# A fused graph-network kernel: the order in which TensorE takes early weight chunks and ring chunks in the third unit

## The edit

The third unit takes pre[0] to pre[2] for n = 0 to 2, then the four chunks that are in the ring for n = 3 to 6, then the remaining six early places for n = 7 to 12, and the ring again for n = 13 to 15. The rows of weights that are loaded into each place, and the counts of s_wused for which the refill of the ring, the gathers into slots 4 to 7 of Gq and the first logit products in RL wait, follow the new order. EARLY_AT lists the n of the nine early places: 0, 1, 2, 7, 8, 9, 10, 11, 12.

```diff
--- before.py
+++ after.py
@@ -54,6 +54,8 @@
 
 PRE_HEAD = 5
 PRE = PRE_HEAD + 4
+RING_FROM = 3
+EARLY_AT = list(range(RING_FROM)) + list(range(RING_FROM + WSLOTS, PRE + WSLOTS))
 TOPS = SPLIT + HH - PRE + PLAIN
 CHUNKS = TOPS + 2 * KC
 PACE = [2, 1, 2, 1, 2] * 3 + [1, 1, 1, 2, 1]
@@ -88,12 +90,17 @@
 assert ROW_SLOT + NT <= NP
 
 
+def order_of(q):
+
+    if q < SPLIT:
+        return q
+    return q + RING_FROM if q < SPLIT + WSLOTS else q + PRE
+
+
 def uses_before(q):
 
     gone = q - WSLOTS
-    if gone < SPLIT:
-        return gone + 1
-    return gone + PRE + 1 if gone < TOPS else TOPS + PRE + (gone - TOPS) // 2 + 1
+    return order_of(gone) + 1 if gone < TOPS else TOPS + PRE + (gone - TOPS) // 2 + 1
 
 
 def gnn_block(nc, x, edge_ids, edge_w, weights, bias_rows, w_a, b_a, l1_bias, out):
@@ -254,7 +261,7 @@
                 sp.dma_start(xs[:, t, :], by_tile(x)[:, t, :]).then_inc(s_x[t], 16)
 
             def load(q):
-                row = (q if q < SPLIT else q + PRE) * P
+                row = order_of(q) * P
                 sp.dma_start(W[:, q % WSLOTS, :], weights[row:row + P, :]).then_inc(s_w[q % WSLOTS], 16)
 
             sp.dma_start(ids[:, :, :], edge_ids).then_inc(s_ids, 16)
@@ -275,7 +282,8 @@
                     n = q // 2 - 2 if q < SPLIT else PRE_HEAD + q - SPLIT
                     if q >= SPLIT:
                         sp.wait_ge(s_wused, q - WSLOTS + 1)
-                    sp.dma_start(pre[n], weights[(SPLIT + n) * P:(SPLIT + n + 1) * P, :]).then_inc(s_pre[n], 16)
+                    row = (SPLIT + EARLY_AT[n]) * P
+                    sp.dma_start(pre[n], weights[row:row + P, :]).then_inc(s_pre[n], 16)
                 if q == 2 * WSLOTS:
                     sp.dma_start(wa[:, :], w_a.broadcast_to((P, D))).then_inc(s_wa, 16)
 
@@ -375,7 +383,7 @@
                 elif i == 0:
                     pool.wait_ge(s_tab[1], 32)
                 elif i >= WSLOTS:
-                    pool.wait_ge(s_wused, SPLIT + PRE_HEAD + i - WSLOTS + 1)
+                    pool.wait_ge(s_wused, SPLIT + EARLY_AT[PRE_HEAD + i - WSLOTS] + 1)
                 t = GATHERED[i]
                 if t == 1:
                     pool.wait_ge(s_tab[3], 16)
@@ -483,7 +491,7 @@
                 if half == 0 and n >= LRING:
                     act.wait_ge(s_placed, n - LRING + 1)
                 elif half == 0:
-                    act.wait_ge(s_wused, SPLIT + PRE_HEAD)
+                    act.wait_ge(s_wused, SPLIT + EARLY_AT[PRE_HEAD - 1] + 1)
                 return nc.scalar.activation(RL[:, n % LRING, half, :], ohs[:, (ENTRY[g] + i) % RING, :].bitcast(f32),
                                             ACT.Copy, scale=val[:, g % 2, i:i + 1])
 
@@ -950,12 +958,14 @@
             for c in range(2):
                 for k in range(KC):
                     n = c * KC + k
-                    q = SPLIT + n - PRE
-                    if n < PRE:
-                        pe.wait_ge(s_pre[n], 16)
+                    if n in EARLY_AT:
+                        early = EARLY_AT.index(n)
+                        pe.wait_ge(s_pre[early], 16)
+                        rows = pre[early]
                     else:
+                        q = SPLIT + n - (RING_FROM if n < RING_FROM + WSLOTS else PRE)
                         chunk_in(q)
-                    rows = pre[n] if n < PRE else W[:, q % WSLOTS, :]
+                        rows = W[:, q % WSLOTS, :]
                     for half in range(2):
                         last = nc.tensor.matmul(psG[:, half, :], hsT[:, c, k, :], rows[:, half * HALF:(half + 1) * HALF],
                                                 start=False, stop=c == 1 and k == KC - 1, skip_group_check=True)
```

## The computation

```python
h = max(layernorm(x), 0)
feat = concat([h[src], h[dst]], axis=1)              # 8448 x 2048
e = concat([relu(feat[:128] @ W_hh + b_hh),          # each W is 2048 x 1024
            relu(feat[128:768] @ W_oo + b_oo),
            relu(feat[768:] @ W_ho + b_ho)])
logit = e @ W_a + b_a
alpha = softmax of logit over the edges of one dst
z = segment_sum(alpha * h[src], dst)
nf2 = concat([h, z], axis=1)
x = x + concat([relu(nf2[:64] @ W_hn + b_hn), relu(nf2[64:] @ W_on + b_on)])
h = max(layernorm(x), 0)
W = zeros(1024, 1024).at[src, dst].add(edge_weight)
out = x + h @ W.T + bias
```

## The kernel as it stood

| | before |
|---|---|
| median of 3 runs (lowest to highest) | 336.26 us (335.31 to 337.56) |
| the profiled execution: its time, its span | 336.7 us, 334.9 us |
| PE busy | 308.0 us (92%) |
| DVE busy | 254.6 us (76%) |
| ACT busy | 177.0 us (53%) |
| POOL busy | 155.4 us (46%) |
| moved by DMA | 122.06 MB, mean 364 GB/s |
| chain that ended last: DMA, POOL, PE, DVE | 33%, 27%, 16%, 11% |

### Profiler output for the unedited kernel

One profiled execution on the slowest core, in us unless ns is written; L12 is line 12 of the kernel. 1 busy time (PEld: TensorE's weight loads), 2 busy tenths in 40 slices (PEclk: granted clock), 3 DMA queues, 4 the chain that ended last, 5 costly groups with the idle time before them and its releaser, 6 DMA issues.

```text
span 334.9 us, 4146 instructions
## 1 busy us (share of the span) xinstructions
PE 308.0 (92%) x1363; PEld 196.9 (59%) x1363; DVE 254.6 (76%) x433; ACT 177.0 (53%) x437; POOL 155.4 (46%) x148
## 2 busy tenths in 40 slices
PE   0899799999999999999999999969998979989995
PEld 0687588845667566557666665655753635533542
DVE  4646526546999999996788888499997979996344
ACT  3863333272367664778546667366544637662102
POOL 3100057405777777778557877368786300000000
PEclk9999899999999999999999999969999996999997
DMA  7999969997999999999999999999999999899303
GB/s 272 333 345 414 397 257 331 382 400 275 374 411 411 410 408 411 407 407 412 416 409 410 409 410 414 414 408 412 408 411 410 408 408 407 310 415 410 112 0 125
DMA packets 34425, 122.06 MB, mean 364 GB/s; under 512 B 4058, under 2 KB 4570, under 8 KB 34404
## 3 DMA queue, kind: packets, MB, share of 16 engines
q0 software_dynamic: 19008, 69.21, 52.7%
q1 hardware_dynamic: 14004, 47.34, 36.9%
q10 hardware_dynamic: 1392, 5.24, 3.9%
HBM read 115.49 MB, written 6.29 MB: 364 GB/s over the span
## 4 chain that ended last, share of the span: by engine, by line
DMA 33%; POOL 27%; PE 16%; DVE 11%; issue 9%; ACT 3%; ACTq 0%; DVEq 0%; POOLq 0%
DMA Gq<-q_ho,ids 24%; POOL Gq L382 15%; POOL Gp L368 11%; PE psG L849 7%; DMA W<-weights 5%; DMA q_ho<-T 3%; DVE Gp L667 3%; PE psG L1062 2%; DVE Wl L620 2%; DVE Gp L671 2%; PE psG L1057 1%; PE psG L1013 1%; DMA xs<-x 1%; PE psW L1051 1%; ACT Wh L412 1%
## 5 line engine op out<-in xcount | busy, mean ns | idle before, releaser
L667 DVE TENSOR_TENSOR Gp<-Gp,Gq 128x1024 f32<-128x1024 f32 x65 | 79.4, 1222 | 25.8 <-DMA Gq<-q_ho,ids 22.8
L382 POOL DMA_INDIRECT Gq<-q_ho,ids x60 | 72.2, 1203 | 48.2 <-DVE Gp L667 19.1
L368 POOL DMA_INDIRECT Gp<-p_ho,ids x60 | 66.2, 1104 | 48.1 <-DMA p_ho<-T 28.2
L991 PE MATMUL psG<-W,hT 128*128 128x512 f32 x192 | 86.4, 601 | 0.0
L671 DVE SCALAR_TENSOR_TENSOR Gp<-Gp,wa 128x1024 f32<-128x1024 f32 x65 | 79.0, 1216 | 0.3
L477 ACT ACTIVATE RW<-ohs,ewh 128x256 fp32r<-128x256 f32 x66 | 33.2, 503 | 59.4 <-DVE ohs L658 55.0
L991 PEld LDWEIGHTS psG<-W,hT 128*128 128x128 f32 x192 | 36.0, 193 | 40.0 <-issue 39.7
L899 PE MATMUL psW<-RW,ohd 128*128 128x256 f32 x264 | 45.0, 293 | 0.2
L899 PE MATMUL psA<-RL,ohd 128*128 128x256 f32 x240 | 37.2, 304 | 4.1 <-ACT RL L487 3.8
L899 PEld LDWEIGHTS psW<-RW,ohd 128*128 128x128 f32 x264 | 36.7, 191 | 3.6 <-issue 2.9
L899 PEld LDWEIGHTS psA<-RL,ohd 128*128 128x128 f32 x240 | 32.6, 203 | 8.3 <-ACT RL L487 7.3
(11 more groups left out here) (174 smaller groups left out, 355.8 us busy)
## 6 DMA issues: line engine op xcount, KB each, us to landing
W<-weights SPq DMA_DIRECT2D x63, 512.0 KB, 7.2
Gp<-weights SPq DMA_DIRECT2D x8, 512.0 KB, 10.4
Gq<-weights SPq DMA_DIRECT2D x4, 512.0 KB, 12.2
pre_f<-weights SPq DMA_DIRECT2D x3, 512.0 KB, 9.4
xs<-x SPq DMA_DIRECT2D x2, 512.0 KB, 3.8
h_rows<-h ACTq DMA_DIRECT2D x1, 1024.0 KB, 4.7
pre_l<-weights SPq DMA_DIRECT2D x2, 512.0 KB, 7.0
p_ho<-T ACTq DMA_DIRECT2D x2, 512.0 KB, 6.0
```

What stands on the lines that cost most here:

```text
L368: nc.gpsimd.indirect_dma_start(out=Gp[:, i % NP, :], out_offset=None, in_=p_oo if t <= OO_TILES else p_ho, in_offset=bass.IndirectOffsetOn ...
L382: nc.gpsimd.indirect_dma_start(out=Gq[:, i % NQ, :], out_offset=None, in_=q_oo if t <= OO_TILES else q_ho, in_offset=bass.IndirectOffsetOn ...
L667: nc.vector.tensor_tensor(Gp[:, i % NP, :], Gp[:, i % NP, :], Gq[:, i % NQ, :], ALU.add).then_inc(s_sum, 1)
L991: last = nc.tensor.matmul(psG[:, 2 * t + half, :], hT[:, k, t * P:(t + 1) * P], W[:, s, half * HALF:(half + 1) * HALF], start=u != 1 and k ...
```

## On the chip

The edit cost 1.8% of the run time.

The changed kernel took 342.64 us (median of 10, 340.94 to 347.07) against 337.04 us before in the same comparison: ratio 1.0179, 95% interval 1.0139 to 1.0218. It is slower by about 6.0 us (0.0179 x 337.04). The ratio leaves out executions in a slower state and so is not quite the quotient of the medians, which lie 5.6 us apart.

The account below looks back on a forecast made before the run. The prediction took DMA transfers to bound the kernel: 6.4 us idle instead of 2.0 adds 4.4 us, so 336.3 + 4.4 = 340.7 us, range 335.3 to 346.

Parts of the forecast that it names:

- The bound: Where the change acts, the 16 DMA engines are the limit; the end moves by the change in their idle time.
- What it takes away: At 78 to 86 us, ring refills issued at about 74 to 81 us fill 2.0 us of idle DMA time.
- What it adds: Gathers into four Gq slots wait for later chunks, moving everything behind the eighth gather from 88 to about 99.5 us.
- The sum: Between 78 and 98.5 us, 14.1 us of DMA work in 20.5 us leaves 6.4 us idle instead of 2.0.
- the term of 4.4 us: Net extra idle time of the DMA engines between 78 and 98.5 us, plus 4.4 us on 336.3 us.
- The way to the other side: Deep row buffers hide late gathers; filled hole (2.0 us) and removed chunk wait (0.3 us) alone count, giving 334.0 us.

## Afterwards

### Why the prediction was right in direction and size, and where a step was short

**The main cause.** The changed kernel is slower by 6.0 us because it holds GpSimd's queue of gathers for 13.3 us, in four waits (four gathers go into slots of Gq, the buffer of gathered rows, whose early weight chunks TensorE now takes later), at a time when few other transfers are queued, and the DMA engines, which bound the time, run empty. Their share between 78 and 110 us fell from 0.95 to 0.78, 5.4 us of transfer time that is not made good later, since they are full (1.03) from 110 to 260 us in both kernels. Two runs frame it: the same waits put into the kernel before, with its order of chunks kept, gave 342.06 us (ratio 1.0172), and the new order without these waits gave 333.21 us (0.9929).

**The bound: right.** The prediction took the DMA engines as the limit and counted idle time in them alone. Five kernels agree with that count, taken from the share between 78 and 110 us, within about 1 us: 5.4 us lost against 6.0 measured in the changed kernel, -2.2 against -2.4 with its four waits removed, 5.1 against 5.8 with these waits put into the kernel before, 0.0 against 0.1 with one long wait of GpSimd at 160 us in the kernel before, 0.7 against 1.7 with 2.1 MB less to load. By bytes moved in that stretch the changed kernel lost 7.6 us, so a fit to the single microsecond is in part luck. The trace alone could mislead here: the chain of waits after gives POOL 36% and DMA 11%, and from 99 us on it follows GpSimd's instructions one after the other. But with 2.1 MB less to load after the hold, the changed kernel took 338.28 us, 4.4 us less, and a hold of 14.19 us at 160 us, where transfers were queued, cost nothing (337.37 us, ratio 1.0002). GpSimd has little room left, however: from 78 us on its waits for VectorE fell from 24.5 us to 5.7. A lower clock of TensorE is not the cause: between 110 and 150 us the granted clock was 1.00 before and 0.96 after, but 0.92 in the faster kernel with fewer bytes.

**What it takes away: right.** The early refills of the ring (the four slots through which the other weight chunks come) were to fill the hole of 2.0 us at 78 to 86 us. They did (share 0.99 and more), and with the waits of the gathers removed that is worth 2.4 us. In the changed kernel it is worth nothing that can be measured: with the hold, the new order took 342.64 us and the old one 342.06 us. The refills then only move into the first hole what would otherwise have been transferred in the second: at 78 to 86, 86 to 98 and 98 to 110 us the share was 1.00, 0.59 and 0.83 with the new order, 0.71, 0.66 and 0.98 with the hold in the old order.

**What it adds: right in the mechanism, short in its length.** The gathers into slots 4 to 7 of Gq were to leave once the tenth to thirteenth chunk is done, the last at 98.5 us; they left at 90.69, 92.41, 96.23 and 99.36 us. The sum was drawn up to 98.5 us and gave 6.4 us of idle time instead of 2.0. Between 86 and 98 us 4.9 us were idle, 1.5 less than that. But the sum took the engines for full as soon as GpSimd was free, and they were not: at 98 to 102 us their share was still 0.56, at 102 to 106 us 0.91, another 2.1 us. Together 7.0 us, so the term of 4.4 us is 5.0 by these stretches, 5.4 by the single stretch from 78 to 110 us (both from rounded shares): two errors partly cancel. By bytes the term is 4.1 us up to 98 us and 3.4 us from 98 to 110 us. Either way the part after 98 us, which the sum put at nothing, is the step that was too small, and with it the forecast of 340.7 us against 342.64 us.

A gather's row is short in the trace (0.94 us) while its data come 5.1 us after issue at the earliest, in the kernel before. The Trainium skill says in "Perfetto Trace Analysis", section "DMA Instruction — SWDGE (GPSIMD)", that the shown end of such an instruction is the end of descriptor generation, not of the data's movement; the rows agree. So a queue that starts again at 99 us does not fill the DMA engines at 99 us. The gathers are only part of it: with the same waits in the old order the ninth gather left just 0.7 us sooner (99.95 against 100.67 us), yet the share from 98 to 110 us was 0.98, not 0.83. There SyncE issued five weight chunks between 90 and 101 us; in the changed kernel, whose refills had been issued by 82.0 us, it issued none until 100.8 us.

**The way to the other side: fell.** In the rival forecast of 334.0 us the buffers of 12 and 8 tiles were to hide the late gathers. VectorE did not stop at once, but it waited for a gather of Gq for 1.72 us at 95 us and for 1.98 us at 111 us, where before it had no such wait between 84 and 126 us; from 78 us on its waits for gathers of q_ho into Gq came to 29.6 us instead of 22.8. In any case a buffer hides lateness, not lost transfer time.

**What stays open.** In the two profiled executions the spans differ by 8.8 us. About 1.4 us of it is in the first four matmuls of a late step, which took 3.09 us instead of 1.72 in a stretch (305 to 310 us) whose granted clock was 0.66, a mean between the levels of 1.2 and 2.4 GHz, after TensorE had waited 0.56 and 0.89 us for ScalarE. With the 7.6 us that the count by bytes gives, the 8.8 us are accounted for within 0.2 us; why shares and bytes differ by 2.2 us stays open, and so does why the profiled execution of after was 2.9 us above its median. The rest between 5.4 us of lost transfer time and 6.0 us measured is within the interval (4.7 to 7.3 us).

### What to carry to other kernels

Where transfers bound the time, add up the requests that the DMA engines have in every stretch: a change pays by the idle time that it fills and costs by the idle time that it opens, and the lateness of one transfer did not count by itself here. When one set of buffers is freed earlier by reordering, look for the set that is freed later in exchange; here an in-order queue of gathers stood behind it, so four late slots stopped everything behind them. In this kernel a hold was harmless where the queues were deep (14.19 us for nothing) and dear where they were empty (13.3 us for about 6). When a held queue starts again, look also at what the other queues have left to issue: without weight chunks the share here was 0.56 for another 4 us.

### What the runs showed of the hardware

Under the same full load the two kinds of transfer wait very differently: in the kernel before, between 90 and 160 us, a weight chunk from SyncE's queue landed 7.2 us after issue in the median (16 chunks, 6.7 to 8.7), a gather of GpSimd into Gq, of the same size, after 18.3 us (24 gathers, 10.0 to 27.4; over the whole kernel 23.2). In the changed kernel the gathers of that stretch landed after 10.2 us, the chunks still after 7.1. In the profile's list of queues GpSimd's gathers make up the software queue (69.21 MB), and SyncE's chunks go by a hardware queue. The Trainium skill states in "DMA: Bandwidth & Descriptors", section "SWDGE vs HWDGE vs iDMA", that hardware and software queues feed different internal queues of each DMA engine and that the engine takes them in turns. That agrees with the short wait of the sparse chunks beside the long one of the many gathers, but no run here tests it by itself.
